# Projection input by features, a new order of the first projection units, and own homes for rotations and the first output weights

## The edit

The host passes a second copy of x, by features (`x_cols`, 512 x 4096); `xT` is loaded from it directly and holds six 128x512 blocks, so that the transposes of x on TensorE and their copies on ScalarE go. The passes over the first batch are cut anew: k of the first half, then k and q0 of the second half, then q0 and v of the first. The second half's x of the first batch lies in `at_sb`. The first four rotations have separate output buffers (`hl`, `x1_hi`, `x1_lo`, half of `x1`), and rotations 4 to 13 alternate between two pairs of buffers. The first batch's Wo has a home of its own over `x1_hi` and `x1_lo`, loaded after score step 96; so its eight x1 transposes come after all eight Wo jobs. The ternary weights' two rounds start at other steps, and their scratch lies in `th`.

```diff
-PASSES = [(0, 0, ("k", "q0")), (0, 1, ("k", "q0", "v")), (0, 0, ("v", "q1", "q2", "q3")), (0, 1, ("q1", "q2", "q3"))] +\
-    [(b, h, ALL) for b in range(1, B) for h in range(2)]
+PASSES = [(0, 0, ("k",)), (0, 1, ("k", "q0")), (0, 0, ("q0", "v")), (0, 1, ("v", "q1", "q2", "q3")),
+          (0, 0, ("q1", "q2", "q3"))] + [(b, h, ALL) for b in range(1, B) for h in range(2)]
...
-X_FIRST = 12
+ROT_DOUBLE = 14
+X_HOMES = 6
...
-        x = [JOB("xT", b, h, p, j) for j in range(4)]
...
+    late = NT if b == 0 else 3
+    for k in range(NT + late):
         if k < NT:
             out.append(JOB("wo", b, 0, k, 0))
-        if k >= 3:
-            out.append(JOB("x1T", b, 0, k - 3, 0))
+        if k >= late:
+            out.append(JOB("x1T", b, 0, k - late, 0))
...
+def x_home(p, c):
+    at = 4 * (p - ONCE + 1) + c if p >= ONCE else c
+    return at % X_HOMES, at // X_HOMES
...
+def rotated_home(u):
+    return int(ROT_FIRST <= u < ROT_DOUBLE and u % 2)
...
+def parts_home(u):
+    return u if u < ROT_FIRST else 3 if u < ROT_DOUBLE and u % 2 else 0
...
-ABS_AT = [2 * i for i in range(PREP)]
-TERN_AT = [55 + 3 * i for i in range(PREP)]
+ABS_AT = [0 + int(4 * i) for i in range(PREP)]
+TERN_AT = [100 + int(3 * i) for i in range(PREP)]
...
     elif what == "load wo":
         out = [ITEM("fill", PROJECTION[-1], 1) if a == B - 1 else ITEM("fill", y_last(a - 1), 1) if a else
-               ITEM("ternary", PREP - 1)]
+               ITEM("scores", 96, 1)]
...
-                if job.kind == "xT":
-                    i = XT[job] - X_FIRST
-                    if i < 0:
-                        tile = x_first[:, XT[job] % 8, :]
-                        pe.wait_ge(s_xfirst[XT[job] % 8], 16)
-                    else:
-                        tile = xs[:, i % 2, :]
-                        pe.wait_ge(s_xin[i % 2], 16 * (i // 2 + 1))
-                    for c in range(DC):
-                        last = nc.tensor.transpose(bank[:, c * P:(c + 1) * P], tile[:, c * P:(c + 1) * P], ident[:, :])
...
-                        last = nc.tensor.matmul(bank[:, :], wr[:, job.i % 2, c, at:at + P], xT[:, c, :],
+                        last = nc.tensor.matmul(bank[:, :], wr[:, job.i % 2, c, at:at + P], x_part(job, c),
...
-            def load_x(i):
-                p, j = divmod(i + X_FIRST, 4)
+            def load_x(p, c):
                 b, h, _ = PASSES[p]
-                if i >= 2:
-                    act.wait_ge(s_ffull, INDEX[X_JOBS[i + X_FIRST - 2]] + 1)
-                act.dma_start(xs[:, i % 2, :], x_tiles[8 * b + 4 * h + j]).then_inc(s_xin[i % 2], 16)
+                home, _ = x_home(p, c)
+                front = x_front(p, c)
+                if front is not None:
+                    act.wait_ge(s_ffull, INDEX[P_LAST[front]] + 1)
+                at = T * b + BANK * h
+                act.dma_start(xT[:, home, :], x_parts[c, :, at:at + BANK]).then_inc(s_xin[home], 16)
...
-                if job.kind == "xT":
-                    nc.scalar.activation(xT[:, :, job.j * P:(job.j + 1) * P], bank[:, :].rearrange("p (c q) -> p c q", c=DC),
-                                         ACT.Copy).then_inc(s_ffree[which], 1)
...
-                if u:
-                    dve.wait_ge(s_hlst, 16 * u)
-                nc.vector.tensor_scalar(hl[:, 0:2, :].bitcast(I32), t4[:, 0:2, :].bitcast(I32), HI_BITS, None,
+                if u >= ROT_FIRST:
+                    stored_parts(dve, front_of(parts_home, u))
+                nc.vector.tensor_scalar(hl_of(u)[:, 0:2, :].bitcast(I32), t4_of(u)[:, 0:2, :].bitcast(I32), HI_BITS, None,
```

More of the change, by code:

```diff
@@ L107, in projection_jobs @@
     for p, (b, h, units) in enumerate(PASSES):
-        x = [JOB("xT", b, h, p, j) for j in range(4)]
-        if units[0] == "v":
-            w = WLOADS.index((p, b, h, "v"))
-            out += [*x[:2], JOB("V", b, h, w, 0), *x[2:], JOB("V", b, h, w, 1)]
-        else:
-            out += x
         for u in units:
             w = WLOADS.index((p, b, h, u))
-            if u == "v" and units[0] != "v":
+            if u == "v":
                 out += [JOB("V", b, h, w, 0), JOB("V", b, h, w, 1)]
-            elif u != "v":
+            else:
                 out += [JOB("E", b, h, w, UNITS.index(u)), JOB("O", b, h, w, UNITS.index(u))]
@@ L153, with pass_of, x_front, x_load @@
 W_LAST = [[j for j in PROJECTION if j.kind in "EOV" and j.i == w][-1] for w in range(len(WLOADS))]
-def x_turned(w, j):
-    p, b, h, _ = WLOADS[w]
-    return JOB("xT", b, h, p, j)
+P_LAST = [[j for j in PROJECTION if WLOADS[j.i][0] == p][-1] for p in range(len(PASSES))]
+def pass_of(job):
+    return WLOADS[job.i][0]
+ONCE = len(PASSES) - 2 * (B - 1)
+LAST_ONCE = [max(p for p in range(ONCE) if PASSES[p][1] == h) for h in range(2)]
+def x_home(p, c):
+    at = 4 * (p - ONCE + 1) + c if p >= ONCE else c
+    return at % X_HOMES, at // X_HOMES
+def x_front(p, c):
+    at = 4 * (p - ONCE + 1) + c - X_HOMES
+    return None if at < 0 else LAST_ONCE[0] if at < 4 else ONCE - 1 + at // 4
+def x_load(p, c):
+    return ITEM("load x", p, c) if p >= ONCE else ITEM("load first", PASSES[p][1], c)
+def front_of(home, u):
+    return max((v for v in range(u) if home(v) == home(u)), default=-1)
+def rotated_home(u):
+    return int(ROT_FIRST <= u < ROT_DOUBLE and u % 2)
+def parts_home(u):
+    return u if u < ROT_FIRST else 3 if u < ROT_DOUBLE and u % 2 else 0
 def y_last(b):
@@ L248, in after @@
         kind = a.kind
[L249 to L255, removed]
+        if kind in "EOV":
+            out = [x_load(pass_of(a), c) for c in range(DC)] + [ITEM("load w", a.i)]
         elif kind == "wo":
@@ L285, in after @@
     elif what == "sum":
-        out = [ITEM("load weight", a, 0)]
+        out = [ITEM("load weight", a, 0)] + [ITEM("store v", V_JOBS[2])] * (a == 0)
     elif what == "load x":
-        out = [ITEM("fill", X_JOBS[X_FIRST + a - 2], 0)] if a >= 2 else []
+        front = x_front(a, b)
+        out = [] if front is None else [ITEM("fill", P_LAST[front], PIECES[P_LAST[front].kind] - 1)]
     elif what == "load w":
@@ L292, in after @@
     elif what == "load first":
-        out = [ITEM("fill", X_JOBS[1], 0)] if a >= 4 else []
+        out = [ITEM("load first", 0, 1)] * a
     elif what in ("load rope", "load lambda"):
-        out = [ITEM("copy", X_JOBS[2 * a if what == "load rope" else 3])]
+        out = [ITEM("load first", 0, 1 + 2 * a if what == "load rope" else 3)]
     elif what == "lambda sums":
@@ L314, in after @@
             out.append(ITEM("load rope", a.h))
-            if u:
-                out.append(ITEM("early", O_JOBS[u - 1]) if u <= ROT_FIRST else ITEM("low", O_JOBS[u - 1], 1))
+            front = front_of(rotated_home, u)
+            if front >= 0:
+                out.append(ITEM("early", O_JOBS[front]) if front < ROT_FIRST else ITEM("low", O_JOBS[front], 1))
         elif a.kind == "wo":
@@ L383, in after @@
     elif what == "load a":
-        out = [ITEM("store a", 8 * (a // 8) + 7)]
+        out = [ITEM("store a", 8 * (a // 8) + 7), ITEM("fill", P_LAST[LAST_ONCE[1]], 1)]
         if a >= 2:
@@ L388, in after @@
         out = [ITEM("fill", PROJECTION[-1], 1) if a == B - 1 else ITEM("fill", y_last(a - 1), 1) if a else
-               ITEM("ternary", PREP - 1)]
+               ITEM("scores", 96, 1)]
     elif what == "load x1":
-        out = [ITEM("store out", JOB("y", a - 1, b // 2, 1, 3)) if a else ITEM("scores", 100, 1)]
+        out = [ITEM("store out", JOB("y", a - 1, b // 2, 1, 3)) if a else ITEM("scores", 100, 1)] + [ITEM("store rotated", O_JOBS[u]) for u in (ROT_DOUBLE - 2, ROT_DOUBLE - 1) if a == b == 0]
     elif what == "store out":
@@ L416 @@
             [ITEM("load rope", h) for h in range(2)], [ITEM("load lambda")], [ITEM("lambda")],
-            *[[ITEM("copy", j) for j in OF_KIND[kind]] for kind in ("xT", "V", "x1T", "up")],
+            *[[ITEM("copy", j) for j in OF_KIND[kind]] for kind in ("V", "x1T", "up")],
             [ITEM("hidden", j) for j in OF_KIND["gate"]], [ITEM("normalise", j) for j in LN_JOBS], [ITEM("sum", i) for i in range(PREP)],
             [ITEM("side", i) for i in range(PREP)],
-            [ITEM("load x", i) for i in range(len(X_JOBS) - X_FIRST)], [ITEM("load w", i) for i in range(len(WLOADS))]],
+            [ITEM("load x", p, c) for p in range(ONCE, len(PASSES)) for c in range(DC)], [ITEM("load w", i) for i in range(len(WLOADS))]],
     "dve": [[ITEM("minimum", n, m) for n, m in _maps],
@@ L432 @@
              [ITEM(what, c) for c in range(CHUNKS) for what in ("group", "settle")]],
-    "sp": [[ITEM("load first", t) for t in range(8)], [ITEM("store v", j) for j in V_JOBS],
+    "sp": [[ITEM("load first", h, c) for h in range(2) for c in range(DC)], [ITEM("store v", j) for j in V_JOBS],
            [ITEM("store rotated", j) for j in O_JOBS], [ITEM("load q", duo) for duo in range(DUOS)],
@@ L477, in in_order @@
     for job in reversed(PROJECTION):
-        if job.kind == "xT":
[L479 to L482, removed]
```

(66 more changed lines are left out.)

69 lines of the change are left out of this document (31 added, 38 removed).

## The program it belongs to

```python
# x: (4, 1024, 512) f32; 16 query heads and 4 key/value heads of width 64, each split in two halves of 32
q, k, v = x @ Wq, x @ Wk, x @ Wv            # 1024, 256, 256 columns
q1, q2, k1, k2 = rope(halves of q and k)
a1, a2 = softmax(causal q1 @ k1.T / sqrt(32)), softmax(causal q2 @ k2.T / sqrt(32))
out = (a1 - lam * a2) @ v
out = group_norm(out over T and the head's width) * gn_w + gn_b
x = layernorm(x + (out * 0.8) @ Wo)
# ternary weights: scale = mean(|W|); W = clip(round(W / scale), -1, 1) * scale
x = layernorm(x + (silu(x @ W_up.T) * (x @ W_gate.T)) @ W_down.T)     # 2048 hidden columns
```

## The kernel as it stood

| what | before |
|---|---|
| median of 3 runs | 2271.28 us (2269.02 to 2272.4) |
| the profiled execution | 2273.72 us, span 2271.9 us |
| PE busy | 2176.8 us (96%) |
| DVE busy | 1705.7 us (75%) |
| ACT busy | 1458.5 us (64%) |
| POOL busy | 1195.5 us (53%) |
| PE's share of the chain that ended last | 75%, issue 5%, DVE 8%, POOL 3%, ACT 2% |
| PE busy from 0 to 62 us | 52.81 us |
| PE busy from 600 to 800 us | 198.71 us |
| first Wo matmul of the first batch | 599.9 us |

### Its profile

One profiled execution on the slowest core, in us unless ns is written; L12 is line 12 of the kernel. 1 busy time (PEld: TensorE's weight loads), 2 busy tenths in 40 slices (PEclk: granted clock), 3 DMA queues, 4 the chain that ended last, 5 costly groups with the idle time before them and its releaser, 6 DMA issues.

```text
span 2271.9 us, 41808 instructions
## 1 busy us (share of the span) xinstructions
PE 2176.8 (96%) x13602; PEld 1400.0 (62%) x13602; DVE 1705.7 (75%) x3829; ACT 1458.5 (64%) x3362; POOL 1195.5 (53%) x1919
## 2 busy tenths in 40 slices
PE   8899888989999999999999999999999999999998
PEld 5567565656666676666666666566666666644443
DVE  4688888888888878888877888887778878732343
ACT  1678676767577777767677767676767777721232
POOL 0566566676655645656654556665544546521232
PEclk9999999999999999999999999999999999999999
DMA  6867575757541323233542323342333111112000
GB/s 220 245 188 234 158 209 159 237 169 221 163 122 56 101 59 103 73 116 102 183 110 61 85 73 95 100 143 66 121 99 84 52 47 57 48 47 74 1 19 19
DMA packets 258005, 256.56 MB, mean 113 GB/s; under 512 B 31360, under 2 KB 199424, under 8 KB 255744
## 3 DMA queue, kind: packets, MB, share of 16 engines
q1 hardware_dynamic: 246016, 220.26, 32.2%
q10 hardware_dynamic: 11776, 33.63, 4.5%
HBM read 182.53 MB, written 71.30 MB: 112 GB/s over the span
## 4 chain that ended last, share of the span: by engine, by line
PE 75%; DVE 8%; issue 5%; POOL 3%; ACT 2%; DVEq 0%; ACTq 0%; POOLq 0%
PE PS L1099 18%; PE PS L1041 10%; PE PS L1022 10%; PE PS L1108 9%; PE PS L1086 9%; PE PS L1003 8%; PE PS L1066 7%; DVE e_long L1363 2%; DVE e_long L1434 1%; PE PS L1074 1%; POOL linv L1290 1%; PE PS L1007 1%; DVE e_short L1363 1%; DVE e_short L1434 1%; POOL coef L1291 1%
## 5 line engine op out<-in xcount | busy, mean ns | idle before, releaser
L1290 POOL TENSOR_TENSOR linv<-lsum,powers 128x2 f32<-128x2 f32 x512 | 407.0, 795 | 453.6 <-ACT e_long L1160 337.7
L1160 ACT ACTIVATE e_long<-e_long,nmax 128x768 f32<-128x768 f32 (+3 forms) x512 | 506.1, 989 | 202.2 <-DVE nmax L1363 199.6
L1363 DVE CUSTOM_DVE_ANT_0 e_long<-PS,mask_b 128x768 f32<-128x768 f32 (+3 forms) x512 | 519.1, 1020 | 100.5 <-PE PS L1022 82.2
L1022 PE MATMUL PS<-kstk,qstk 128*128 128x384 f32 (+5 forms) x1536 | 470.2, 411 | 25.6 <-DVE nmax L1363 16.6
L1022 PEld LDWEIGHTS PS<-kstk,qstk 128*128 128x128 f32 x1536 | 268.9, 191 | 161.9 <-issue 92.2
L1150 ACT ACTIVATE dt_long<-PS 128x512 f32<-128x512 f32 (+3 forms) x544 | 259.7, 516 | 102.6 <-PE PS L1003 99.5
L1434 DVE SCALAR_TENSOR_TENSOR e_long<-e_long,coef 128x1024 f32<-128x1024 f32 (+3 forms) x256 | 277.0, 1082 | 57.2 <-POOL coef L1291 56.3
L1066 PE MATMUL PS<-xT,wr 128*128 128x512 f32 x640 | 308.6, 614 | 4.7 <-ACT dt_short L1150 1.0
L1160 ACT ACTIVATE e_short<-e_short,nmax 128x384 f32<-128x384 f32 (+3 forms) x512 | 284.1, 560 | 17.0 <-DVE nmax L1363 16.6
L1303 POOL TENSOR_TENSOR hid<-th,hid 128x512 f16<-128x512 f32 x128 | 148.3, 1161 | 233.6 <-ACT hid L1203 139.4
L1003 PE MATMUL PS<-ident,e_long 128*128 128x128 f32 x1664 | 240.4, 277 | 26.0 <-DVE e_long L1434 11.9
(11 more groups left out here) (111 smaller groups left out, 3299.8 us busy)
## 6 DMA issues: line engine op xcount, KB each, us to landing
qstk<-dq SPq DMA_DIRECT2D x512, 128.0 KB, 2.9
dq<-hl SPq DMA_DIRECT2D x32, 1024.0 KB, 5.2
wr<-in_w_proj ACTq DMA_DIRECT2D x48, 512.0 KB, 4.5
kstk<-dk SPq DMA_DIRECT2D x64, 256.0 KB, 5.3
da<-ra SPq DMA_DIRECT2D x32, 512.0 KB, 3.5
at_sb<-da SPq DMA_DIRECT2D x32, 512.0 KB, 4.2
dk<-hl SPq DMA_DIRECT2D x8, 1024.0 KB, 4.5
wt<-in_w_up SPq DMA_DIRECT2D x16, 512.0 KB, 6.3
```

The source lines that it names most:

```text
L1022: last = nc.tensor.matmul(slot[:, h, :], qstk[:, duo % 4, 2 * r + m, :].bitcast(F32R), kstk[:, g % 2, m, h * w:(h + 1) * w].bitcast(F32R), ...
L1160: nc.scalar.activation(e, e, ACT.Exp, bias=nmax[:, u % 8:u % 8 + 1], scale=-1.0, accum_out=lsum[:, n % 4, m:m + 1]).then_inc(s_exp, 1)
L1290: link(nc.gpsimd.tensor_tensor(linv[:, a % 8, :], lsum[:, a % 4, :], mone, ALU.pow))
L1363: nc.vector.tensor_tensor_reduce(out, slot, mask, -1.0, -NEG, ALU.add, ALU.min, nmax[:, u % 8:u % 8 + 1]).then_inc(s_negmax, 1)
```

## On the chip

The edit saved 2.4% of the run time.

The kernel after takes 2217.97 us (median of 4 runs, 2215.81 to 2220.13) against 2271.2 us before. The ratio is 0.9764, with a 95% interval of 0.9748 to 0.9779: 53 us less. The profiled executions show 57.6 us less span (2271.9 to 2214.3).

What follows compares the result with a forecast made beforehand. TensorE was taken to bound the kernel, with holes before 600 us from attention's chain and the supply of fills. 2271.3 - 25.2 (transposes) - 4 (start) - 16 (holes) = 2226 us, range 2206 to 2247 us.

Steps and rivals of the forecast that it cites:

- The transposes: On TensorE, all 160 transposes of x go, taking off 25.2 us; no other TensorE work is removed or added.
- The start: Waits for the first x tiles (5.9 us) and the copy to `xT` shrink; counted as 4 us off.
- The first scores: Attention's scores begin near 46 us instead of 62.37, 16 us earlier, with the third projection unit ending near 28 us.
- The holes: TensorE's 54.1 us of idle time between 62 and 600 us; displaced projection work fills them, taking 16 us off.
- two homes for rotations: Before 600 us, they let fills go into TensorE's holes more often; no separate size given.
- The slower end: New order makes TensorE wait in line; holes grow from 54 to about 95 us, giving 2283 us; slower's chance 0.03.

## Review

### Why the prediction was right or wrong

The prediction was 2226 us with a range of 2206 to 2247; the measured time is 2218 us. Its sum held by terms that missed in both directions.

**The transposes: 25.2 us, gone from TensorE; counting them in full was a little too much.** The forecast was that all 160 transposes of x go and count in full. They are gone from the trace, 17.1 + 8.1 us. With 176 such transposes (24.4 us) put back as work that nobody reads and every engine's order unchanged, TensorE was busy 20.4 us more and the kernel took 2232.9 in place of 2218.0 us, 15 us more (18.5 by the profiles). What did not come through was at the very start, where 3.5 us of them ran in the wait for the weights and the first unit took 2.2 us less; no hole took any of it (35.9 against 34.1 us of idle time from 62 to 600 us). This is the one part of the change whose gain is shown apart from the order. It did not come through alike in a new order: with the x by features alone, the kernel took 2262 us, a ratio of 0.996 to before, since the order planned anew had 8.4 us more of idle time after 600 us and a mean clock of 0.986.

**The start: 4 us, wrong.** The units were to start as soon as x and weights have landed, with 4 us less idle time. They did start sooner, at 8.65 us in place of 10.79, but idle time up to 62 us is 9.4 us, as before (9.2). The first transposes had run for 4.2 us within the 10.79 us, and now TensorE stands idle for all of the 8.65 us until the first weights have landed. So of the 4.2 us of transposes and the 4 us of waits that the forecast takes off here, the start gained 2.1 us. The wait for the weights was the limit, and the forecast had no term for it.

**The first scores: 46 us expected, 51.5 measured.** The direction held. The third unit ended at 31.8, not 28 us: it began later than foreseen, and the first unit took 9.2 us, not 7. The kernel before had the slow first unit too (16.1 us for its first two units against 14.0 for the next two), so it is no new cost, but the forecast left it out. The 19 us from the last unit to the scores held (19.7).

**The holes: 16 us, a little too small.** They shrank by 20.0 us. That projection work moves into them is what the trace shows (29.3 us less of projection left when the first batch's attention is stored). The forecast said that two homes for rotations let fills go in more often. The runs show this only by way of the planned order. With the order planned for one home, the kernel took 2254.5 us with one home and 2250.8 us with all the new ones, which their intervals don't tell apart; so in that order the extra homes saved no time that can be resolved. Of the eleven kernels, all whose order was planned with two homes had 34 to 48 us of holes, all others 51 to 54 us. Wo was expected to start well ahead of 599.9 us by its own home. It started at 591.0 us, and with Wo and the weights' rounds set back, in a new order, at 587.9 us, with a time of 2219.6 us; neither a sooner start nor a gain by the home is shown. The slower end that the forecast named, holes that grow to about 95 us by waits for x blocks and late ternary weights, did not come: from 62 to 600 us the view of TensorE's waits has none for an x block.

**A term that was missing: 10.4 us of busy time at the same instructions.** Some 7 us of it are clock by the estimate (mean 0.989 to 0.992). The forecast said that nothing but the transposes would leave TensorE.

**The main cause.** The profiled kernel lost 57.6 us: 25.2 us of transposes that TensorE no longer does, 22.0 us of TensorE's idle time (20.0 of them between 62 and 600 us, which earlier projection work fills) and 10.4 us of faster execution of the same work. Two runs show what stands behind these. The transposes put back, with the order kept, cost 15 us. The order alone, set to the one planned for a single home, with the instructions, buffers and waits of the kernel after, cost 33 us (2250.8 against 2218.0). Each was measured by itself, and the two need not add up. So the larger part of the gain is the order that the planner makes once it knows of the new homes, and it does not follow from the homes alone which order it finds: one assumed duration changed from 1.72 to 1.74 us took the kernel after from 2218 to 2245 us, with the same homes in the plan; the kernel before did not react to the same edit (2270.6 us). Nudged against nudged, the change is worth 25.5 us (2270.6 to 2245.1); at the planner's own numbers it is worth 53. By this pair about half of the measured gain depends on which order the planner finds. That 25.5 lies near the 25.2 us of the transposes proves nothing, as they came to 15 us in the test. So the forecast of 2226 us owes some of its closeness to luck: its mechanism has no term for the order found, and one nudge put the kernel 19 us above it, though still inside the range.

**What stays open.** Setting back the passes alone took 2238.6 us, the rotations' homes alone 2254.5, the two later homes alone 2257.9. All had a new order, and these differences of 21 to 40 us are of the size of the nudge's 27, so no price of a single part follows from them. One nudge of each kernel doesn't tell how wide orders scatter. The order of after is not the only good one: with Wo and the weights' rounds set back, most of TensorE's items stood elsewhere, and the kernel took 2219.6 us. Which wait starts the extra idle time in the nudged order was not traced.

### What to carry to other kernels

Where a planner in the file fixes the order, an edit with a new order tests the edit and the order together: freeze the order, or nudge an assumed duration of both kernels, before a difference of the size that such a nudge makes (here 27 us, 1.2%) is put down to a part. Work taken from the engine that bounds this kernel was not lost in a stretch with 6% of idle time (34 of 538 us) while the order was kept; what was lost of it had run inside a wait for something else. Buffers can act through the planner, which then places work elsewhere, and not only by shorter waits on the chip; the test is the same order with and without them.

### What the runs showed of the hardware

The first unit of the kernel after took 9.2 us, against 7.0 us for the later ones. Its first five matmuls took 1061 to 1193 ns each, the later ones mostly 593. With 16 transposes run in the wait before it, none took over 697 ns and the unit took 7.1 us, although the DMA engines were as busy (a share of about 1.0 from 9 to 12 us in both). The granted clock of that stretch is printed as 1.00, so these records miss whatever slowed the first unit. Later they show the slow level. The timeline of TensorE in the kernel after, first at the full clock, then behind a wait for ScalarE:

```profile
132.48 1.09 PE L1096 MATMUL PS<-dt_short,vkv 128*64 128x128 f32 x16
...
226.37 0.41 PE L1077 MATMUL PS<-kstk,qstk 128*128 128x128 f32 x2 [2.85 <-ACT dt_long L1205]
...
228.47 1.51 PE L1077 MATMUL PS<-kstk,qstk 128*128 128x512 f32 x4 [0.55 <-ACT dt_long L1205]
229.91 1.55 PE L1096 MATMUL PS<-dt_short,vkv 128*64 128x128 f32 x12
```

Sixteen matmuls of the values take 1.09 us, but twelve take 1.55 us just after idle times of 2.85 and 0.55 us, and the granted clock is 0.91 from 220 to 240 us: 0.57 from 228 to 232 us, mostly the level of 1.2 GHz, and 1.00, the level of 2.4 GHz, from 232 us on. The Trainium skill ("TensorE: Matmul & The Clock Gate", Part 1: The HAM clock gate) says that the gate passes either all pulses or half of them and that activity opens it; these rows agree. So an idle time can cost more than its length: the kernel after with the nudged planner, with 17.3 us more idle time, was also busy 9.8 us longer for the same instructions. The two do not go in step, though: with the old passes idle time was 19.8 us more, and busy time only 3.1 us.

A wait of one instruction holds all that stands behind it. The Trainium skill ("PSUM — Partial Sum Buffer", Engine vs sequencer instructions) states that matmuls start in program order. The 2.85 us wait above is in line with it: TensorE ran nothing until the copy on ScalarE (`dt_long`) that the scores waited for was done, and then began with them. Whether anything further on was ready is not shown. In this way an order that differs in small places may cost time; which waits make up the 27 us was not traced.
